# Reordering the opening of a transformer kernel: maxima and exponentials of a group ahead of the normalisation of later groups, one rsqrt chain for two groups, first weights split by GpSimd

**Profile.** One profiled execution on the slowest core, in us unless ns is written; L12 is line 12 of the kernel. 1 busy time (PEld: TensorE's weight loads), 2 busy tenths in 40 slices (PEclk: granted clock), 3 DMA queues, 4 the chain that ended last, 5 costly groups with the idle time before them and its releaser, 6 DMA issues. The chain is left out here.

```text
span 1519.8 us, 25804 instructions
## 1 busy us (share of the span) xinstructions
PE 1427.4 (94%) x9260; PEld 1265.6 (83%) x9260; DVE 853.5 (56%) x1674; ACT 716.7 (47%) x1985; POOL 646.4 (43%) x522
## 2 busy tenths in 40 slices
PE   4799999999999987999999999998799999888997
PEld 4699999989999976888888888885699999767886
DVE  6734334334345774534334443458577778678985
ACT  4665544445444454322222222235577777643443
POOL 0043421331234540456373736432466666434553
PEclk9999999999999998999999999999799999999999
DMA  6201010000000001423132323500111111000000
GB/s 228 108 1 62 22 56 2 1 29 29 1 1 1 2 1 62 94 65 115 62 114 62 94 84 116 175 31 22 35 36 36 35 35 36 15 1 8 14 14 21
DMA packets 37017, 73.20 MB, mean 48 GB/s; under 512 B 6996, under 2 KB 13460, under 8 KB 35384
## 3 DMA queue, kind: packets, MB, share of 16 engines
q1 hardware_dynamic: 35256, 69.16, 14.6%
q10 hardware_dynamic: 1664, 2.76, 0.6%
HBM read 61.27 MB, written 2.24 MB: 42 GB/s over the span
## 5 line engine op out<-in xcount | busy, mean ns | idle before, releaser
L1256 POOL TENSOR_TENSOR in_lo<-inner,in_hi 128x512 fp32r<-128x512 f32 x100 | 129.4, 1294 | 240.0 <-ACT in_hi L1195 240.0
L1190 ACT ACTIVATE m_bank<-m_bank 128x512 f32<-128x512 f32 x100 | 58.1, 582 | 293.9 <-PE m_bank L951 293.9
L1229 DVE TENSOR_TENSOR gated<-m_bank,spread_cw 128x512 f32<-128x512 f32 x100 | 69.2, 692 | 213.6 <-ACT m_bank L1190 210.1
L721 POOL TENSOR_TENSOR b_prob<-b_prob,b_rec 128x512 f32<-128x512 f32 x64 | 66.7, 1042 | 252.7 <-DVE b_rec L684 252.7
L949 PE MATMUL m_bank<-m_hT_hi,m_hi 128*128 128x512 f32 x400 | 160.2, 401 | 0.6 <-DVE gated L1229 0.6
L951 PE MATMUL m_bank<-m_hT_hi,m_lo 128*128 128x512 f32 x400 | 158.9, 397 | 0.0
L950 PE MATMUL m_bank<-m_hT_lo,m_hi 128*128 128x512 f32 x400 | 158.9, 397 | 0.0
L619 ACT ACTIVATE b_prob<-b_prob,b_nmax 128x128 f32<-128x128 f32 x256 | 99.2, 389 | 79.4 <-DVE b_nmax L678 79.4
L951 PE MATMUL m_bank<-m_hi,in_lo 128*128 128x256 f32 x400 | 112.8, 282 | 0.0
L950 PE MATMUL m_bank<-m_lo,in_hi 128*128 128x256 f32 x400 | 112.3, 281 | 0.0
L949 PE MATMUL m_bank<-m_hi,in_hi 128*128 128x256 f32 x400 | 111.8, 280 | 0.0
(11 more groups left out here) (309 smaller groups left out, 4304.2 us busy)
## 6 DMA issues: line engine op xcount, KB each, us to landing
spread_cw<-cw_rows SPq DMA_DIRECT2D x104, 128.0 KB, 2.9
w_raw<-in_w_attn SPq DMA_DIRECT2D x8, 1024.0 KB, 5.9
t_swapped<-t_straight SPq DMA_DIRECT2D x128, 64.0 KB, 2.0
m_raw<-in_w_moe SPq DMA_DIRECT2D x20, 384.0 KB, 3.8
spread_cw<-cw_rows SPq DMA_DIRECT2D x16, 224.0 KB, 2.9
fw_raw<-in_w_ffn SPq DMA_DIRECT2D x1, 3072.0 KB, 9.9
spread_cw<-cw_rows SPq DMA_DIRECT2D x16, 192.0 KB, 2.8
spread_cw<-cw_rows SPq DMA_DIRECT2D x16, 160.0 KB, 2.9
```

What stands on the lines that cost most here:

```text
L721: pool.tensor_tensor(prob[:, h], prob[:, h], over_groups(rec[:, j % 2, h]), ALU.mult).then_inc(norm_done, 1)
L1190: act.activation(g_ps[i % 2][:], g_ps[i % 2][:], ACT.Silu).then_inc(silu_done, 1)
L1229: ve.tensor_tensor(gated[:, par], g_ps[par][:], spread_cw[:, j], ALU.mult).then_inc(gated_done, 1)
L1256: pool.tensor_tensor(in_lo[:, i % RING], inner[:, i % 2], in_hi[:, i % RING].bitcast(F32), ALU.subtract).then_inc(in_lod, 1)
```

**Old kernel.**

| what | value |
|---|---|
| time, median of 3 runs | 1521.84 us (1519.69 to 1522.64) |
| profiled execution: its own time | 1521.56 us |
| profiled execution: span | 1519.8 us |
| mean granted TensorE clock over the span | 0.982 |
| 0 to 10 us: busy PE / DVE / ACT / POOL | 0.00 / 2.82 / 1.28 / 3.61 us |
| 10 to 20 us: the same | 5.43 / 7.73 / 5.23 / 0.00 us |
| 20 to 30 us: the same, granted clock 0.76 | 5.25 / 7.39 / 5.41 / 0.00 us |
| 30 to 40 us: the same, granted clock 0.90 | 7.74 / 6.65 / 5.32 / 0.00 us |
| 40 to 50 us: the same, granted clock 0.83 | 7.11 / 8.38 / 9.22 / 0.00 us |
| 50 to 60 us: the same, granted clock 0.83 | 6.43 / 8.04 / 3.73 / 0.00 us |
| 60 to 70 us: the same, granted clock 1.00 | 9.07 / 7.95 / 5.07 / 0.55 us |
| 70 to 80 us: the same, granted clock 1.00 | 10.00 / 4.75 / 7.30 / 4.81 us |

**Task.**

```python
def _layernorm(x, axis=-1, eps=1e-05):
    m = jnp.mean(x, axis=axis, keepdims=True)
    v = jnp.var(x, axis=axis, keepdims=True)
    return (x - m) / jnp.sqrt(v + eps)

def _L0_xattn_ref(hidden_states, memory_tokens, memory_mask):
    B, S, D = hidden_states.shape
    scale = 1.0 / jnp.sqrt(jnp.asarray(D, hidden_states.dtype))
    scores = jnp.einsum('bsd,bmd->bsm', hidden_states, memory_tokens) * scale
    neg_inf = jnp.asarray(-1e+30, scores.dtype)
    scores = jnp.where(memory_mask[:, None, :], scores, neg_inf)
    attn = jax.nn.softmax(scores, axis=-1)
    readout = jnp.einsum('bsm,bmd->bsd', attn, memory_tokens)
    valid_b = jnp.any(memory_mask, axis=-1)
    out = jnp.where(valid_b[:, None, None], readout, jnp.zeros_like(readout))
    return out

...
    x = x + _L0_xattn_ref(_layernorm(x, axis=-1), ctx_2048, mask_BxS2_bk0)   # the opening, phase_a
    x = x + _L0_ffn_ref(_layernorm(x, axis=-1), ...)    # attention of 16 heads, then experts
    x = x + _L1_xattn_ref(_layernorm(x, axis=-1), ctx_2048, ...)
    x = x + _L1_ffn_ref(_layernorm(x, axis=-1), ...)
```

**Patch.**

- The first group of `X` is loaded in two halves, and all of `X` is requested ahead of the context and the weights.
- The chain of `invert` is separated from the aggregation. Groups 2 and 3 share one chain, which now comes after the maxima of group 0; groups 0 and 1 keep their own.
- The orders of ScalarE, TensorE and VectorE change: maxima, exponentials and probability transposes of a group stand ahead of the normalisation or the scores of later groups.
- The transposes of `xn` wait for one batch at a time, and the scores for one half of the contraction at a time; the mask bias is added first.
- `valid`, a reduction of the mask on VectorE, is gone: a comparison in the multiplication of `rec` takes its place.
- The split of the first weights moves from ScalarE (`w.hi`) and VectorE (`w.lo`) to GpSimd.
- Preparation of group 0 for the next phase is last on TensorE, ScalarE and VectorE. The statistics of group 2 move from the opening to the start of the next phase.

```diff
--- before.py
+++ after.py
@@ -90,13 +90,15 @@
         instruction.then_inc(self.chain, 1)
         ve.wait_ge(self.chain, self.links)
 
-    def invert(self, ve, tiles):
-
-
-        c = slice(tiles[0], tiles[-1] + 1)
+    def aggregate(self, ve, tiles):
         for t in tiles:
             last = ve.bn_aggr(self.mv[:, t], self.st[:, t])
         self.link(ve, last)
+
+    def invert(self, ve, tiles):
+
+
+        c = slice(tiles[0], tiles[-1] + 1)
         self.link(ve, ve.tensor_scalar(self.va[:, c], self.mv[:, c, 1], LN_EPS, None, ALU.add))
         rsqrt_steps(ve, lambda instruction: self.link(ve, instruction), self.va[:, c], self.rs[:, c], self.nt[:, c],
                     self.nu[:, c])
@@ -116,13 +118,13 @@
     def act_tiles(self, act, e, g, xn, of):
 
 
-        act.wait_ge(self.inverse, GROUPS + 2 * of - 1)
+        act.wait_ge(self.inverse, GROUPS + 2 * of - 2)
         for b in range(GROUP):
             t = g * GROUP + b
             last = act.activation(e.Y[:, t], e.X[:, t], ACT.Identity, scale=self.rs[:, t:t + 1], bias=self.shift[:, t:t + 1])
         last.then_inc(self.y_done, 1)
         act.wait_ge(self.y_done, g + 1)
-        act.wait_ge(self.inverse, GROUPS + 2 * of)
+        act.wait_ge(self.inverse, GROUPS + 2 * of - 1)
         for b in range(GROUP):
             t = g * GROUP + b
             last = act.activation(xn[:, b], e.Y[:, t], ACT.Copy, scale=self.rr[:, t:t + 1])
@@ -177,7 +179,6 @@
         mask8 = sb("mask8", [P, BATCHES * P], U8)
 
         mbias = mw.hi[:].rearrange("p j c -> p (j c)")[:, 0:BATCHES * P]
-        valid = sb("valid", [P, BATCHES])
         nmax, sums, rec = (sb(n, [P, BATCHES]) for n in ("nmax", "sums", "rec"))
         xn = sb("xn", [P, 2, GROUP, D])
         lnT = later[:, KT * BATCHES * P:KT * (BATCHES * P + 2 * GW)].rearrange("p (a k c) -> p a k c", a=2, k=KT)
@@ -186,7 +187,7 @@
         bank = [ctx.enter_context(nc.psum_tensor(f"a_bank{i}", [P, GW], F32)) for i in range(8)]
         xT_ps, sc_ps, pT_ps, av_ps = bank[0:2], bank[2:4], bank[6:8], bank[4:6]
 
-        x_in = [sem(f"x_in{g}") for g in range(GROUPS)]
+        x_half, x_in = sem("x_half"), [sem(f"x_in{g}") for g in range(GROUPS)]
 
         ctx_in, ctxT_in = ([sem(f"{n}{g}") for g in range(2)] for n in ("ctx_in", "ctxT_in"))
         mask_in, ln1_in = sem("mask_in"), sem("ln1_in")
@@ -201,6 +202,13 @@
             tiles = slice(g * GROUP, (g + 1) * GROUP)
             sp.dma_start(e.X[:, tiles], ins["x"][tiles].rearrange("b p d -> p b d")).then_inc(x_in[g], 16)
 
+        def sp_x_first(sp):
+
+
+            for n, half in enumerate((x_half, x_in[0])):
+                tiles = slice(2 * n, 2 * n + 2)
+                sp.dma_start(e.X[:, tiles], ins["x"][tiles].rearrange("b p d -> p b d")).then_inc(half, 16)
+
         def sp_ctx(sp, g):
             tiles = slice(g * GROUP, (g + 1) * GROUP)
             sp.dma_start(ctxn[:, tiles], ins["ctx"][tiles].rearrange("b p d -> p b d")).then_inc(ctx_in[min(g, 1)], 16)
@@ -211,16 +219,25 @@
         with nc.Block() as block:
             @block.sync
             def _(sp):
-                sp_x(sp, 0)
+                sp_x_first(sp)
                 sp_x(sp, 1)
+                sp_x(sp, 2)
+                sp_x(sp, 3)
                 sp_ctx(sp, 0)
-                sp_x(sp, 2)
                 sp_weights(sp, 0)
-                sp_x(sp, 3)
                 sp_ctx(sp, 1)
                 sp_weights(sp, 1)
                 sp_ctx(sp, 2)
                 sp_ctx(sp, 3)
+
+            def flat(a):
+                return a.rearrange("p a k c -> p (a k c)")
+
+            def pool_weights(pool, n):
+                pool.wait_ge(w_in[n], 16)
+                copy_pool(pool, e, flat(w.hi[:, n]), flat(w.raw[:, n])).then_inc(w_hi, 1)
+                pool.wait_ge(w_hi, n + 1)
+                pool.tensor_tensor(flat(w.lo[:, n]), flat(w.raw[:, n]), flat(w.hi[:, n]).bitcast(F32), ALU.subtract)
 
             @block.gpsimd
             def _(pool):
@@ -239,23 +256,17 @@
                 pool.tensor_scalar(e.ident_r[:], e.ident[:], 1.0, None, ALU.mult).then_inc(consts, 1)
                 pool.wait_ge(mask_in, 16)
                 pool.tensor_scalar(mbias, mask8[:], 1.0e30, -1.0e30, ALU.mult, ALU.add).then_inc(consts, 1)
-
-            def flat(a):
-                return a.rearrange("p a k c -> p (a k c)")
-
-            def act_weights(act, n):
-                act.wait_ge(w_in[n], 16)
-                act.activation(flat(w.hi[:, n]), flat(w.raw[:, n]), ACT.Copy).then_inc(w_hi, 1)
+                pool_weights(pool, 0)
+                pool_weights(pool, 1)
 
             def act_xn(act, g):
-                act.wait_ge(gn.inverse, g + 1)
+                act.wait_ge(gn.inverse, min(g, 2) + 1)
                 if g >= 2:
                     act.wait_ge(x_turned, g - 1)
                 for b in range(GROUP):
                     t = g * GROUP + b
-                    last = act.activation(xn[:, g % 2, b], e.X[:, t], ACT.Identity, scale=gn.rs[:, t:t + 1],
-                                          bias=gn.shift[:, t:t + 1])
-                last.then_inc(ln_out, 1)
+                    act.activation(xn[:, g % 2, b], e.X[:, t], ACT.Identity, scale=gn.rs[:, t:t + 1],
+                                   bias=gn.shift[:, t:t + 1]).then_inc(ln_out, 1)
 
             def act_lnT(act, g):
 
@@ -290,50 +301,51 @@
                 act_xn(act, 0)
                 act_lnT(act, 0)
                 act_xn(act, 1)
+                act_exp(act, 0)
                 act_lnT(act, 1)
+                act_pT(act, 0)
                 act_xn(act, 2)
-                act_exp(act, 0)
-                act_pT(act, 0)
+                act_exp(act, 1)
                 act_lnT(act, 2)
-                act_weights(act, 0)
+                act_pT(act, 1)
                 act_xn(act, 3)
-                act_exp(act, 1)
                 act_lnT(act, 3)
-                act_pT(act, 1)
-                act_weights(act, 1)
-                act.wait_ge(x_turned, 3)
-                gn.act_tiles(act, e, 0, xn[:, 0], 1)
                 act_exp(act, 2)
                 act_pT(act, 2)
+                act_exp(act, 3)
+                act.wait_ge(x_turned, 3)
+                act_pT(act, 3)
+                gn.act_tiles(act, e, 0, xn[:, 0], 1)
                 act.wait_ge(ln1_in, 16)
                 gn.act_high(act, w, 0, xT_ps)
-                act_exp(act, 3)
-                act_pT(act, 3)
 
             def pe_turn_x(pe, g):
-                pe.wait_ge(ln_out, g + 1)
                 if g >= 1:
                     pe.wait_ge(lnT_out, KT * g)
-                for k in range(KT):
-                    for b in range(GROUP):
+                for b in range(GROUP):
+                    pe.wait_ge(ln_out, GROUP * g + b + 1)
+                    for k in range(KT):
                         mm = pe.transpose(xT_ps[k][:, b * P:(b + 1) * P], xn[:, g % 2, b, k * P:(k + 1) * P], e.ident[:])
                 mm.then_inc(x_turned, 1)
 
             def pe_scores(pe, g):
+
+
                 pe.wait_ge(ctxT_in[min(g, 1)], 16 if g == 0 else 16 * (GROUPS - 1))
-                pe.wait_ge(lnT_out, KT * g + KT)
                 if g == 0:
                     pe.wait_ge(consts, 3)
                 if g >= 2:
                     pe.wait_ge(exp_done, GROUP * (g - 1))
-                for b in range(GROUP):
-                    t = g * GROUP + b
-                    for k in range(KT):
-                        pe.matmul(sc_ps[g % 2][:, b * P:(b + 1) * P], lnT[:, g % 2, k, b * P:(b + 1) * P],
-                                  ctxT[:, k, t * P:(t + 1) * P], start=(b == 0 and k == 0), stop=False,
-                                  skip_group_check=True)
-                pe.matmul(sc_ps[g % 2][:], e.ident_r[:], mbias[:, g * GW:(g + 1) * GW], start=False, stop=True,
-                          skip_group_check=True).then_inc(scores_done, 1)
+                pe.matmul(sc_ps[g % 2][:], e.ident_r[:], mbias[:, g * GW:(g + 1) * GW], start=True, stop=False,
+                          skip_group_check=True)
+                for k in range(KT):
+                    pe.wait_ge(lnT_out, KT * g + k + 1)
+                    for b in range(GROUP):
+                        t = g * GROUP + b
+                        mm = pe.matmul(sc_ps[g % 2][:, b * P:(b + 1) * P], lnT[:, g % 2, k, b * P:(b + 1) * P],
+                                       ctxT[:, k, t * P:(t + 1) * P], start=False, stop=(k == KT - 1),
+                                       skip_group_check=True)
+                mm.then_inc(scores_done, 1)
 
             def pe_turn_p(pe, g):
                 pe.wait_ge(exp_done, GROUP * g + GROUP)
@@ -360,28 +372,31 @@
                 pe_scores(pe, 0)
                 pe_turn_x(pe, 1)
                 pe_turn_p(pe, 0)
+                pe_scores(pe, 1)
                 pe_turn_x(pe, 2)
                 pe_av(pe, 0)
-                pe_scores(pe, 1)
+                pe_turn_p(pe, 1)
+                pe_scores(pe, 2)
```

(47 more changed lines are left out.)

**Estimate beforehand.** The opening was taken as a chain hopping between engines, with VectorE busiest or nearly so in its later tens of microseconds. Sum: 1521.8 - 8 (earlier boundary) + 0.7 (moved statistics) = 1514.5 us, range 1510.5 to 1519.

**Outcome.** New time over old: 1.0053, so slower.

The changed kernel takes 1531.1 us (median of seven runs; 1528.41 to 1535.98), the kernel before 1522.64 us (also seven, beside it; 1519.69 to 1527.8). The ratio is 1.0053, 95% interval 1.0036 to 1.0069: slower, where 1514.5 us was forecast. The profiled execution, the fastest of the seven, has a span of 1526.6 us.

A forecast was written before the change was run, and what follows sets the result against it.

The forecast's parts named there:

- inside the opening: GpSimd's four passes over 2048 columns take about 21 us, from weights landed by about 25 us, ending near 46.
- The forecast's case for slower: In the opening, GpSimd and VectorE slow each other; passes end near 67 us, boundary 6 us later, 1528 us; slower 0.04.
- forecast boundary of 53 us: End of the opening: following the new orders, the next phase starts near 53 us, about 8 us sooner.
- What leaves VectorE's queue: In the opening: low halves 4.6 us, validity reduction 2.3, one inversion chain 2.3, four statistics 1.41; 10.6 us out.
- The first maxima: In the opening: from 23.25 to near 21 us, behind one less chain and no validity reduction.
- The first hops: Start of the opening: hops shorten, as eight transposes that started at 13.35 us now run behind each normalisation.
- 0.7 us for the statistics of group 2: Start of the next phase: 1.41 us of moved statistics delays the first evictions, of which 0.7 us is counted.

**Why the prediction was wrong.**

It forecast 1514.5 us, faster by about 7 us; the kernel became slower, 1531.1 us against 1522.64. In what follows the boundary is the moment at which the next phase starts, 60.93 us in the kernel before, and a pass is one GpSimd instruction over 2048 columns of the first weights; four passes split them into high and low parts.

**The main cause.** GpSimd's four passes held up small VectorE instructions on the critical path. In the changed kernel the joint rsqrt chain of groups 2 and 3, twelve dependent VectorE instructions of 8 elements per partition, started at 22.27 us, 0.2 us after the first pass, and one of its instructions waited out each of the four. It took 17.3 us. With the split back on ScalarE and VectorE, and nothing else undone, it took 2.4 us, the next phase started at 55.87 instead of 68.82 us, and the kernel took 1520.01 instead of 1531.1 us. With only the split moved to GpSimd in the kernel before, the time was 1535.28 us against 1522.89. Cutting the same passes into eight pieces brought the chain to 6.4 us and the time to 1522.21 us, so the wait lasts until the running GpSimd instruction ends.

The Trainium skill, "SBUF — State Buffer", section "Who interferes with whom", states that VectorE and GpSimd share a port pair as an exclusive lock held for a whole instruction, and that a VectorE instruction with two SBUF inputs, or `tensor_scalar` in a two-port mode, contends while one with at most one SBUF input outside those modes does not. The traces agree: two-input and `tensor_scalar` instructions waited 3.40 to 4.36 us, and a reciprocal beside a pass took 0.17 us; in which mode the `tensor_scalar` ran no row shows. The same section of the Trainium skill says that issue order decides who blocks; here GpSimd's pass had started first in each of the four cases.

**The step that failed** was the one that put GpSimd's work "inside the opening" and counted it as free because it would end in time. It did end in time, at 33.87 + 4.51 = 38.4 us, earlier than the forecast 46: the weights had landed by 22.0 us, not 25, and the passes took 3.6 and 4.5 us, not the 5.2 us scaled from 1294 ns for 512 columns. When GpSimd ends was not the question; what VectorE did meanwhile was. The term put at nothing measured about 15 us in the chain (17.3 - 2.4) and 12.95 us at the boundary (68.82 - 55.87). The forecast's case for slower named the contention but gave it the wrong form: passes that take twice as long and delay the boundary themselves, giving 1528 us. That this comes within 3 us of the measured time is luck. The passes were not slowed; VectorE was, in its cheapest instructions. Four passes of 16.2 us in all could each hold one small instruction for nearly their whole length, so the bound was near the 15 us that were lost. Against the forecast boundary of 53 us the measured one is 15.8 us late.

**The steps that held, in part.** What leaves VectorE's queue was to come off the time nearly one to one. With all of the change but the move of the split, VectorE had about 6 us less to do in the opening (the validity reduction, one chain, four statistics); the boundary was at 55.87 us against 60.93 before, and the ratio is 0.9972 (0.9956 to 0.9988). The forecast of 53 had no low parts on VectorE, which are 4.6 us of its queue in that run. In every run either VectorE made these low parts itself or GpSimd's passes held it up somewhere, so whether 53 can be reached stays open. The first maxima were put near 21 us and came at 21.66.

**A smaller miss.** The first hops were to shorten. The first shift came later, at 13.12 instead of 10.93 us: the first group of `X` now arrives in two loads, and the statistics of its second half started at 9.75, where all four had started at 6.90 in the kernel before:

```profile
6.90 1.41 DVE L153 BATCH_NORM_STATS2 stats<-X 128x6 f32<-128x256 f32 x4 [6.90 <-DMA X<-in_x]
```

The first eight transposes then started at 14.07 us instead of 13.35. The first maxima came earlier all the same because of VectorE's own queue, which runs up to them without idle time in both kernels: no validity reduction (2.3 us), one chain less (2.3 us) and a shorter wait for the second group of `X` (0.57 instead of 1.62 us), less 1.8 us for the statistics of group 3, which now stand ahead of them. The pipelined transposes gained nothing there. No run put the single load back, so what the two loads cost at the end stays open.

**Behind the boundary** the forecast added 0.7 us for the statistics of group 2, which moved there and were to delay the first evictions of the next phase. That term came out as 1.3 us, and by another cause. With the split put back, VectorE's first copy out of PSUM came 8.60 us after the boundary, against 7.28 before; but TensorE did not wait for it, being busy without a gap from the boundary to the first attention scores in both kernels. That stretch took 9.76 us against 8.43, because TensorE's granted clock was 0.85 there and 1.00 before. The first products in the timeline of TensorE, with the split put back:

```profile
55.88 0.76 PE L972 MATMUL b_ring<-hT_hi,w_hi 128*128 128x512 f32 x1 [2.66 <-PEq L219]
56.44 0.63 PE L973 MATMUL b_ring<-hT_lo,w_hi 128*128 128x512 f32 x1
...
58.58 0.50 PE L972 MATMUL b_ring<-hT_hi,w_hi 128*128 128x512 f32 x1
58.91 0.39 PE L973 MATMUL b_ring<-hT_lo,w_hi 128*128 128x512 f32 x1
```

Starts are 0.43 us apart until 58.6 us, at the lower of the two clock levels (1.2 GHz), and 0.23 us after it, where the kernel before has 0.23 nearly from its start. Over the six intervals that is about 1.2 us. The granted clock was 0.73 in the ten microseconds from 50 to 60 us; TensorE had been busy 3.95 of the ten before them.

The shift of the boundary carries to the end nearly one to one: +7.9 us gave a ratio of 1.0053 (about +8.1 us), +10.8 gave 1.0083 (about +12.6), and -5.1 gave 0.9972 (about -4.3). With the passes behind the joint chain the boundary was 2.1 us earlier and the ratio 0.9999, with the pieces 1.8 us earlier and 1.0007. So 0.2 to 2.9 us seem to be lost behind it, of the size of the intervals' half width; the clock explains 1.3 us of it where it was read.

**What to carry to other kernels.**

Before bulk work moves to GpSimd, look at what VectorE does in that stretch. If there is a dependent chain of small instructions on SBUF, each long GpSimd instruction can hold one of them for its whole length, so price the move as the sum of the passes, not as zero, even where GpSimd has tens of idle microseconds. Keep such work in short instructions, at some cost on GpSimd (4.62 us for eight pieces of 256 columns against 3.60 for the whole), or beside reciprocals, reductions, statistics and additions that read PSUM, which were not held here. In a profile, look for small VectorE instructions with a duration far above their usual one: they count as busy, and no idle time gives them away.

**What the runs showed of the hardware that was not expected.**

- A VectorE instruction of 8 elements per partition took up to 4.36 us instead of 0.17 beside a GpSimd pass that had started before it. GpSimd itself was not slowed: 3.59 to 3.60 and 4.50 to 4.54 us per pass in all three kernels with whole passes, and 3.60 too where no VectorE instruction was held beside it.
- With pieces of 256 columns the two engines took turns: nearly always one small VectorE instruction, 0.53 to 0.65 us long, for each piece.
- A subtraction of 128x2048 took 4.5 us on GpSimd and 2.29 us on VectorE, a factor of 2.0. The Trainium skill, "GPSIMD Engine Reference", section "4.1 Engine selection", gives GpSimd about two times VectorE's time for two-input operations; the trace agrees.
- Two loads of 256 KB in a row let the statistics of the second half start only at 9.75 us, where a single load of 512 KB had all four start at 6.90 us. No run shows why.
